# Three sweeps of a recurrent convolution handed over: ScalarE fills PSUM and copies out, VectorE splits, GpSimd rests

## The chip, the core and the metric

The kernel runs on one core of a Trainium2 chip. The metric is device time in microseconds (us) of one execution, as the median of several runs. The core has TensorE (in the profile PE for matmuls, PEld for weight loads), VectorE (DVE), ScalarE (ACT), GpSimd (POOL) and SyncE (SP), which here issues all DMAs. Each engine works off its own list of instructions in order and waits on semaphores that other engines or DMAs raise. Matmuls write to PSUM; the other tensors of the sweeps lie in SBUF.

## The reference

An image x of 4 x 48 x 256 x 256 goes through four layers. Layers 1 and 2, cut down here, are sweeps: a line of the image is the line of the input plus a one-dimensional convolution (5 taps, 48 to 48 channels) of the line computed just before it.

```python
def step(w, b):
    def f(carry, inp):
        nxt = inp + _conv1d(carry, w, b)
        return (nxt, nxt)
    return f
xs = jnp.moveaxis(x, 2, 0)
d0 = xs[0]
_, d_rest = jax.lax.scan(step(down_w, down_b), d0, xs[1:])
D = jnp.concatenate([d0[None], d_rest], 0)
...
_, u_rest = jax.lax.scan(step(down_w, down_b), u0, seq)
...
_, r_rest = jax.lax.scan(step(right_w, right_b), r0, ws[1:])
...
_, l_rest = jax.lax.scan(step(left_w, left_b), l0, R[Ww - 2::-1])
```

Each layer has four sweeps one after the other: down over 256 rows, up over 255, right over 256 columns, left over 255. The input of a layer is normalized by groups of channels, and its output is added to that input. Layer 0 is an attention over channels, layer 3 a gated convolution with a filter in the frequency domain.

## The kernel before, in words

Each layer is two phases, `down_up_phase` and `right_left_phase`, with names that begin with `du_` and `rl_` in the profile. A line holds 4 images of 256 pixels; even and odd pixels lie on 2 x 48 = 96 partitions, so that a line is 96 x 512 numbers. It is computed in two halves of 256 numbers, the chains c = 0 and 1. Sixteen lines are a block, and a sweep has 16 blocks (NB).

The arithmetic is float32 made of two parts: a line is split into a high part (`high`, rounded to the matmul's type) and a low part (`low`, the remainder). The convolution of one half line is nine matmuls (L276): three shifts, each of high weights by high part, low weights by high part, high weights by low part. They sum in PSUM in one of four places (`sums`, DEPTH = 4). `high` and `low` are rings of two lines. The next line's matmuls of a chain wait for the high part of that chain (`rounded`), and the last three of them for its low part (`rest`).

In the down, up and right sweeps VectorE's `add` takes the matmuls' sum from PSUM and the input line, and writes the new line twice: L323 adds into `high`, L324 adds into the tile of results (`lines` or `state`). The remainder, line minus high part, is made by GpSimd (`take_rest`, L334) and for one image of chain 0 by VectorE (L327). Before the first line, its matmuls run on zeros.

In the left sweep (`filled_back`) the work is shared in another way. ScalarE copies the input line into PSUM (`fill`, L640) two lines ahead, TensorE adds its matmuls onto it (`start=False`), VectorE casts the sum into `high` (L341) and subtracts for `low` (L343, both in `split`), and ScalarE copies the sum out (`keep_state`, L647). GpSimd adds the residual (L733), VectorE takes statistics (L139), and in layer 2 ScalarE also repacks results for layer 3 (L658).

ScalarE's other work in `down_up_phase`: in the down sweep it normalizes each loaded block in place, one activation of 96 x 2048 numbers for each of the four images (L446), as soon as the load has landed. In the up sweep it copies each finished line from `state` into the result tile `wide` (L439), each number of a run of 8 with a stride.

SyncE's order in the down sweep: it issues the loads of blocks 0 and 1 into the two tiles `wide` (L382). For each block n it then waits until both chains have finished the last line of block n (`hold_stepped`), issues the load of block n+2 in two parts, and right after it the store of the lines of block n (L385). The right sweep goes in the same order.

Of the kernel before, what the change touches and what calls it, by code (L numbers as in the profile page):

```python
# [26 lines left out]
BLK = 16  # L27
# [186 lines left out]
STEPS = 2 * H - 1  # L214


class Chain:
# [6 lines left out]
    def __init__(self, nc, ph):  # L224
        self.nc, self.ph = nc, ph
        self.high = ph.sb("high", [C2 + 1, RING, B, PITCH], F32R)
        self.low = ph.sb("low", [C2 + 1, RING, B, PITCH], F32R)
        self.sums = [ph.ps(f"sum{k}", (128, 1024)) for k in range(DEPTH)]
        self.cleared, self.flagged = ph.sem("cleared"), ph.sem("flagged")
# [3 lines left out]
        self.stepped = [ph.sem(f"stepped{c}") for c in range(CHAINS)]  # L233
        self.rest = [ph.sem(f"rest{c}") for c in range(CHAINS)]
        self.half_rest = ph.sem("half_rest")
# [27 lines left out]
    def conv(self, pe, t, r, c, taps, filled=False, first=False, after_plain=True):  # L263
# [5 lines left out]
        for w, x in ((w_high, self.high), (w_low, self.high), (w_high, self.low)):  # L269
            if x is self.low and not first:  # L270
                pe.wait_ge(self.rest[c], t)
                if c == 0 and after_plain:
                    pe.wait_ge(self.half_rest, t)
            for k in range(3):
# [3 lines left out]
                                           start=(n == 0 and not filled), stop=(n == 8),  # L278
                                           skip_group_check=filled)
# [3 lines left out]
    def plain_there(self, pe, taps):  # L283
        pe.wait_ge(self.cleared, 4)
        for r in range(BLK):
            if r == RING:
                pe.wait_ge(self.flagged, 1)
            for c in range(CHAINS):
                self.conv(pe, r, r, c, taps, first=(r == 0))
        with pe.Fori(1, NB) as i:  # L290
            for r in range(BLK):
                for c in range(CHAINS):
                    self.conv(pe, BLK * i + r, r, c, taps)

    def plain_back(self, pe, taps):
        with pe.Fori(0, NB - 1) as i:
            for r in range(BLK):
                for c in range(CHAINS):
                    self.conv(pe, H + BLK * i + r, r, c, taps)
        for r in range(BLK - 1):  # L300
            for c in range(CHAINS):
                self.conv(pe, H + BLK * (NB - 1) + r, r, c, taps)

    def filled_back(self, pe, taps):

        def step(t, r, first=False):
            pe.wait_ge(self.filled, t - TURN)
            for c in range(CHAINS):
                self.conv(pe, t, r, c, taps, filled=True, after_plain=first)

        for r in range(BLK):
            step(H + r, r, first=(r == 0))
        with pe.Fori(1, NB - 1) as i:
            for r in range(BLK):
                step(H + BLK * i + r, r)
        for r in range(BLK - 1):
            step(H + BLK * (NB - 1) + r, r)

    def add(self, dve, t, r, c, row_in, row_out, view):

        dve.wait_ge(self.conved[c], t + 1)
        total = view(self.half_line(r, c).rearrange("p (b n) -> p b n", b=2))
        self.nc.vector.tensor_tensor(view(self.high_of(r, 2 * c, 2)), total, row_in, ALU.add).then_inc(self.rounded[c], 1)  # L323
        self.nc.vector.tensor_tensor(view(row_out), total, row_in, ALU.add).then_inc(self.stepped[c], 1)  # L324
        if c == 0:
            dve.wait_ge(self.stepped[0], t + 1)
            self.nc.vector.tensor_tensor(self.low_of(r, 1, 1), row_out[:, 1:2, :], self.high_of(r, 1, 1), ALU.subtract)\  # L327
                .then_inc(self.half_rest, 1)

    def take_rest(self, pool, t, r, c, state):  # L330

        pool.wait_ge(self.stepped[c], t + 1)
        nb = 1 if c == 0 else 2
        self.nc.gpsimd.tensor_tensor(self.low_of(r, 2 * c, nb), state[:, 0:nb], self.high_of(r, 2 * c, nb), ALU.subtract)\  # L334
            .then_inc(self.rest[c], 1)
# [10 lines left out]
    def hold_stepped(self, eng, count):  # L346
        for c in range(CHAINS):
            self.ph.hold(eng, self.stepped[c], count)
# [9 lines left out]

def down_up_phase(nc, src_name, src, taps, scale, shift, down, dst):
# [4 lines left out]
    with Phase(nc, "du") as ph:  # L364
        wide = [ph.sb(f"wide{k}", [C2, TILE]) for k in range(2)]
        lines = [ph.sb(f"lines{k}", [C2, BLK, B, PAIRS]) for k in range(2)]
        state = ph.sb("state", [C2, DEPTH, B, PAIRS])
        keep = ph.sb("keep", [C2, B, PAIRS])
# [5 lines left out]
        normed, placed, kept = ph.sem("normed"), ph.sem("placed"), ph.sem("kept")  # L374
# [4 lines left out]
        def _(sp):  # L379
# [7 lines left out]
            def load_back(i, k):  # L387

                m = 2 * i + k
                ch.hold_stepped(sp, H + BLK - 2 + BLK * m)  # L390
# [4 lines left out]
            def store_back(i, k):  # L395
                m = 2 * i + k
                ph.hold(sp, placed, BLK * m + BLK)
# [12 lines left out]
            sp.wait_ge(kept, 1)  # L410
# [10 lines left out]
        def _(act):  # L421
            def result(k, r):
                return step_view(wide[k][:, :], False, BLK - 1 - r, 0, B)

            def back(i, first=False):
                for k in range(2):
                    m = 2 * i + k
                    if not first:
                        act.wait_ge(back_out[k], 64 * i)
                    for r in range(BLK):  # L430
                        for c in range(CHAINS):
                            act.wait_ge(ch.stepped[c], H + BLK * m + r)
                        if first and k == 0 and r == 0:
                            nc.scalar.copy(keep[:, :, :], lines[1][:, BLK - 1])
                            nc.scalar.copy(result(0, 0), by_sub_block(lines[1][:, BLK - 1])).then_inc(placed, 1)
                            act.wait_ge(placed, 1)
                            act.sem_inc(kept, 1)
                        else:
                            nc.scalar.copy(result(k, r), by_sub_block(state[:, (TURN + r) % DEPTH])).then_inc(placed, 1)  # L439

            with act.Fori(0, NB // 2) as i:
                for k in range(2):
                    act.wait_ge(loaded[k], PARTS_IN * i + PARTS_IN)
                    v = wide[k][:, :].rearrange("p (k b s) -> p k b s", b=B, s=SUB)
                    for b in range(B):
                        nc.scalar.activation(v[:, :, b], v[:, :, b], ACT.Identity, bias=shift[:, b:b + 1],  # L446
                                             scale=scale[:, b:b + 1]).then_inc(normed, 1)
            back(0, first=True)
            with act.Fori(1, NB // 2) as i:
                back(i)  # L450

        @block.tensor
        def _(pe):
            ch.plain_there(pe, taps)
            ch.plain_back(pe, taps)

        @block.vector
        def _(dve):
            def there(i, first=False):
                for k in range(2):  # L460
                    n = 2 * i + k
                    if not first:
                        dve.wait_ge(stored[k], 16 * i)
                    for r in range(BLK):
                        for c in range(CHAINS):
                            if r == 0:
                                dve.wait_ge(normed, B * n + 2 * c + 2)
                            ch.add(dve, BLK * n + r, r, c, step_view(wide[k][:, :], True, r, 2 * c, 2),
                                   lines[k][:, r, 2 * c:2 * c + 2, :], by_sub_block)

            def back(i, first=False, last=False):
                for k in range(2):
                    m = 2 * i + k
                    for r in range(BLK):
                        if first and k == 0 and r == 0:
                            continue
                        if r == BLK - 1 and not (first and k == 0) and not (last and k == 1):
                            dve.wait_ge(back_in[k], 32 * i + 32 * k)
                        if last and k == 1 and r == BLK - 1:
                            row = keep  # L480
                        elif r == BLK - 1:
                            row = lines[k][:, BLK - 1]
                        else:
                            row = lines[1 - k][:, BLK - 2 - r]
                        slot = (TURN + r) % DEPTH
                        for c in range(CHAINS):
                            if c == 0 and not (first and k == 0 and r <= DEPTH):
                                dve.wait_ge(placed, BLK * m + r - DEPTH + 1)
                            ch.add(dve, TURN + BLK * m + r, TURN + r, c, row[:, 2 * c:2 * c + 2, :],
                                   state[:, slot, 2 * c:2 * c + 2, :], by_column)  # L490

            there(0, first=True)
# [1730 lines left out]
```

## Time and profile before

| | us |
|---|---|
| median of 3 runs (9957.05 to 9973.75) | 9957.96 |
| profiled execution, its own time | 9970.61 |
| its span, first to last instruction | 9968.8 |
| down, up, right, left sweep of layer 1 | 573.6, 563.6, 566.2, 556.6 |

The span is one execution's, so durations of the trace are summed against 9970.61 us, and a difference found there is carried to the median. The stretches of the sweeps are read from the timeline: each begins with the first instruction by which VectorE (ScalarE at the left sweep) takes up a line of that sweep. Busy time of TensorE in the profile has matmul ends that are modelled, and a matmul's row of x3 stands for three that follow each other. "PEclk" is TensorE's granted clock as a share of full speed; it has two levels here, 0.5 and 1.0, so a mean between them is a mix in time.

### The profile page before, as it was taken

The page shows a single profiled execution, that of the slowest core. Times are in us where ns is not written, and L with a number is a line of the kernel's source. Part 1 is how long each engine was busy: PE and PEld are TensorE (multiplying, and loading weights), DVE is VectorE, ACT ScalarE, POOL GpSimd, SP SyncE. Part 2 cuts the span into 40 slices and gives each one's busy share as a digit, 9 for nine tenths or more (in the row PEclk, how much of TensorE's full clock was granted, in tenths as well). Part 3 has the DMA queues.
Part 4 walks back from the last instruction along what each step waited for, and adds up shares of the span by engine and source line. Part 5 has one row for each costly group of instructions (what it writes and reads, how often), then busy time and mean ns, then how long its engine had stood idle before and what let it go on. Part 6 is the DMA issues. An engine that isn't in the chain of part 4 may idle for free. (4 is left out here: it accounts for less than half of the span.)

```text
span 9968.8 us, 201048 instructions
## 1 busy us (share of the span) xinstructions
PE 9312.1 (93%) x67960; PEld 8648.4 (87%) x67960; DVE 7567.0 (76%) x17507; ACT 3297.2 (33%) x3571; POOL 4818.1 (48%) x4443
## 2 busy tenths in 40 slices
PE   5999789997999899997999989988599999999989
PEld 5999756667999899997999989988599999999954
DVE  7778256556888688997888868878698888889954
ACT  2332145542235400343225510277433333333300
POOL 3555134334555455775555545656355454545500
PEclk9999699998999999998999999999799999999999
DMA  6553068777855555676875555599688888888879
GB/s 195 172 172 118 13 167 201 196 187 137 177 139 178 168 173 179 206 266 154 178 150 161 178 161 177 168 286 296 154 129 133 130 134 127 134 126 136 131 267 367
DMA packets 1283866, 1725.21 MB, mean 173 GB/s; under 512 B 834106, under 2 KB 1179520, under 8 KB 1208960
## 3 DMA queue, kind: packets, MB, share of 16 engines
q1 hardware_dynamic: 1283296, 1718.10, 69.1%
q8 instruction: 299, 4.90, 0.2%
q14 instruction: 271, 2.22, 0.1%
HBM read 845.92 MB, written 578.81 MB: 143 GB/s over the span
## 5 line engine op out<-in xcount | busy, mean ns | idle before, releaser
L276 PE MATMUL du_sum<-du_high,sw_down_high 96*96 96x256 f32 x6132 | 1080.4, 285 | 69.2 <-DVE du_high L323 42.2
L276 PE MATMUL du_sum<-du_low,sw_down_high 96*96 96x256 f32 x6132 | 1114.5, 290 | 0.2
L276 PE MATMUL du_sum<-du_high,sw_down_low 96*96 96x256 f32 x6132 | 1072.9, 283 | 1.0 <-issue 1.0
L733 POOL TENSOR_TENSOR rl_wide<-rl_wide,rl_state 96x512 f32<-96x512 f32 x510 | 843.9, 1655 | 384.3 <-ACT rl_state L647 384.3
L1816 PE MATMUL gf_four<-gf_full_high,l_w_hid_full_high 128*128 128x256 f32 x3072 | 884.4, 288 | 51.5 <-DMA gf_left<-gf_full_high 46.1
L971 POOL TENSOR_TENSOR gf_full_low<-gf_sums,gf_full_high 96x2080 fp32r<-96x2080 f32 x128 | 596.0, 4656 | 613.4 <-DVE gf_hid_a L1900 608.4
L276 PEld LDWEIGHTS du_sum<-du_high,sw_down_high 96*96 96x96 f32 x6132 | 824.5, 163 | 77.3 <-DVE du_high L323 44.1
L334 POOL TENSOR_TENSOR du_low<-du_lines,du_high 96x128 fp32r<-96x128 f32 (+1 forms) x1024 | 617.1, 603 | 563.2 <-DVE du_lines L324 563.2
L334 POOL TENSOR_TENSOR rl_low<-rl_lines,rl_high 96x128 fp32r<-96x128 f32 (+1 forms) x1024 | 616.8, 602 | 535.9 <-DVE rl_lines L324 535.9
L1816 PE MATMUL gf_four<-gf_full_low,l_w_hid_full_high 128*128 128x256 f32 x3072 | 869.8, 283 | 4.6 <-DMA gf_left<-gf_full_low 4.6
L1816 PE MATMUL gf_four<-gf_full_high,l_w_hid_full_low 128*128 128x256 f32 x3072 | 873.3, 284 | 0.0
L1816 PE MATMUL gf_four<-gf_left,l_w_hid_left_twice 128*128 128x256 f32 x3072 | 871.2, 284 | 0.0
L1816 PE MATMUL gf_four<-gf_left,l_w_hid_left_low 128*128 128x256 f32 x3072 | 869.8, 283 | 0.0
L334 POOL TENSOR_TENSOR du_low<-du_state,du_high 96x128 fp32r<-96x128 f32 x1020 | 615.4, 603 | 518.6 <-DVE du_state L324 518.6
L965 POOL TENSOR_TENSOR gf_sums<-gf_block 96x520 f32<-96x520 f32 x512 | 602.7, 1207 | 525.7 <-DVE gf_hid_a L1900 517.9
L276 PEld LDWEIGHTS du_sum<-du_high,sw_down_low 96*96 96x96 f32 x6132 | 827.7, 163 | 1.1 <-issue 1.1
L276 PEld LDWEIGHTS du_sum<-du_low,sw_down_high 96*96 96x96 f32 x6132 | 792.4, 163 | 37.1 <-issue 1.1
L439 ACT COPY du_wide<-du_state 96x512 f32<-96x512 f32 x510 | 624.0, 1224 | 508.8 <-DVE du_state L324 508.8
L1282 POOL TENSOR_TENSOR co_low<-co_raw,co_high 128x2880 fp32r<-128x2880 f32 x64 | 510.7, 7979 | 526.7 <-ACT co_high L1274 526.7
L640 ACT COPY rl_sum<-rl_lines 96x512 f32<-96x512 f32 x510 | 326.6, 641 | 1198.7 <-DVE rl_lines L324 1198.7
L1300 PE MATMUL co_x_rest<-co_high,co_pair 128*96 128x432 f32 x2048 | 709.4, 360 | 0.0
L971 POOL TENSOR_TENSOR va_full_low<-va_block,va_full_high 96x1300 fp32r<-96x1300 f32 x128 | 384.7, 3021 | 565.9 <-ACT va_full_high L921 565.9
(230 smaller groups left out, 25450.3 us busy)
## 6 DMA issues: line engine op xcount, KB each, us to landing
co_raw<-in_x_chunks SPq DMA_DIRECT2D x64, 1728.0 KB, 7.0
du_wide<-x SPq DMA_DIRECT2D x64, 1536.0 KB, 20.8
up<-du_wide SPq DMA_DIRECT2D x128, 768.0 KB, 12.3
down<-du_lines SPq DMA_DIRECT2D x28, 3072.0 KB, 27.4
right<-rl_lines SPq DMA_DIRECT2D x28, 3072.0 KB, 17.2
rl_wide<-up SPq DMA_DIRECT2D x64, 1024.0 KB, 10.5
rl_wide<-x SPq DMA_DIRECT2D x32, 2048.0 KB, 16.2
x<-rl_wide SPq DMA_DIRECT2D x32, 2048.0 KB, 10.8
```

Source lines behind the costliest of these rows:

```text
L276: mm = self.nc.tensor.matmul(self.half_line(r, c), w[0:kk, k, :], x[0:kk, (r - 1) % RING, 2 * c:2 * c + 2, k:k + PAIRS], start=(n == 0 and ...
L334: self.nc.gpsimd.tensor_tensor(self.low_of(r, 2 * c, nb), state[:, 0:nb], self.high_of(r, 2 * c, nb), ALU.subtract)\
L439: nc.scalar.copy(result(k, r), by_sub_block(state[:, (TURN + r) % DEPTH])).then_inc(placed, 1)
L640: nc.scalar.copy(ch.line(t), lines[n % 2][:, at].rearrange("p b n -> p (b n)")).then_inc(ch.filled, 1)
L733: nc.gpsimd.tensor_tensor(at, at, by_sub_block(row), ALU.add).then_inc(placed, 1)
L965: last = g.tensor_tensor(self.sums4[:, 4 * t:4 * t + 4, :], d[x], d[y], op)
L971: g.tensor_tensor(self.full["low"][u % self.slots][0:C2, :, :], rows, self.full["high"][u % self.slots][0:C2, :, :], ALU.subtract).then_in ...
L1282: nc.gpsimd.tensor_tensor(low[n % SPLITS][:, :, :], raw[n % RAW_TILES][:, 1:NR, :], high[n % SPLITS][:, 1:NR, :], ALU.subtract)\
L1300: nc.tensor.matmul(s[0:C2, 0:REACH * (hi - lo)], w, high[:, y:y + REACH, lo:hi], start=begin and at == a, stop=end and at == a + 1)
L1816: mm = nc.tensor.matmul(four[tile][t // 2][:, (t % 2) * HN:(t % 2 + 1) * HN], w[0:k, t, 128 * tile:128 * tile + 128], px[0:k, 4 * t + 2 * ...
```

## The change

In all sweeps a line now goes the way of the left sweep. TensorE waits for a fill of every line, the matmuls never start a sum afresh (`start=False`), and eight matmuls on zeros ahead of the first fill (`prime`) set up the four places in PSUM. VectorE's work is `split` for both chains, in one loop per sweep. GpSimd only clears at a phase's start, and adds the residual in the left sweep. ScalarE fills two lines ahead (AHEAD_FILL) and copies out with `keep`: to `lines` in the down and right sweeps, in the up sweep with the stride straight into the result tile, so that `state` goes there. The four activations that normalize a block stand in the down sweep between the copies of the block before, at its lines 5, 8, 11 and 13 (NORM_AT); the first of them waits for the load. SyncE issues a load when the last line of a block is filled, and the store only when it is copied out.

```diff
+    def prime(self, pe, taps):
+
+        pe.wait_ge(self.cleared, 4)
+        for r in range(DEPTH):
+            for c in range(CHAINS):
+                mm = self.nc.tensor.matmul(self.half_line(r, c), taps[0][0:C2, 0, :],
+                                           self.high[0:C2, RING - 1, 2 * c:2 * c + 2, 0:PAIRS], start=True, stop=True)
+            mm.then_inc(self.primed, 1)
...
-                                           start=(n == 0 and not filled), stop=(n == 8),
-                                           skip_group_check=filled)
+                                           start=False, stop=(n == 8), skip_group_check=True)
...
+    def conv_line(self, pe, t, r, taps, first=False):
+        pe.wait_ge(self.filled, t + 1)
+        for c in range(CHAINS):
+            self.conv(pe, t, r, c, taps, first)
...
+    def fill(self, act, t, r, row, first=False):
+
+        if not first:
+            act.wait_ge(self.copied, t - DEPTH + 1)
+        self.nc.scalar.copy(row[0](self.line(r).rearrange("p (b n) -> p b n", b=B)), row[1]).then_inc(self.filled, 1)
+
+    def keep(self, act, t, r, row):
+
+        for c in range(CHAINS):
+            act.wait_ge(self.rest[c], t + 1)
+        self.nc.scalar.copy(row[1], row[0](self.line(r).rearrange("p (b n) -> p b n", b=B))).then_inc(self.copied, 1)
...
+    def split_line(self, dve, t, r):
         for c in range(CHAINS):
-            self.ph.hold(eng, self.stepped[c], count)
+            self.split(dve, t, r, c)
...
+NORM_AT = (5, 8, 11, 13)
...
             with sp.Fori(0, LAST // 2) as i:
                 for k in range(2):
-                    ch.hold_stepped(sp, BLK * (2 * i + k) + BLK)
+                    ph.hold(sp, ch.filled, BLK * (2 * i + k) + BLK)
                     load(2 * i + k + 2, k)
+                    ph.hold(sp, ch.copied, BLK * (2 * i + k) + BLK)
                     store(2 * i + k, k)
...
+            def norm(i, k, b):
+
+                if b == 0:
+                    act.wait_ge(loaded[k], PARTS_IN * i + PARTS_IN)
...
+            def there(i, first=False, last=False):
+
+                for k in range(2):
+                    for r in range(BLK):
+                        if r in NORM_AT and not (last and k == 1):
+                            norm(i + k, 1 - k, NORM_AT.index(r))
...
+                        r_in = r + AHEAD_FILL
+                        fill_there(i + (BLK * k + r_in) // (2 * BLK), (k + r_in // BLK) % 2, r_in % BLK,
+                                   first=(first and k == 0 and r_in < DEPTH))
+                        keep_there(i, k, r, first)
...
+            def keep_back(i, k, r, first):
+                if r == 0 and not first:
+                    act.wait_ge(back_out[k], 64 * i)
+                ch.keep(act, TURN + BLK * (2 * i + k) + r, TURN + r, (by_sub_block, result(k, r)))
...
+            for b in range(B):
+                norm(0, 0, b)
+            act.wait_ge(ch.primed, DEPTH)
+            for r in range(AHEAD_FILL):
+                fill_there(0, 0, r, first=True)
...
         @block.vector
...
+            with dve.Fori(0, NB) as i:
+                for r in range(BLK):
+                    ch.split_line(dve, BLK * i + r, r)
...
         @block.gpsimd
         def _(pool):
             ch.clear(pool)
-            with pool.Fori(0, NB // 2) as i:
-                for k in range(2):
-                    for r in range(BLK):
-                        for c in range(CHAINS):
-                            ch.take_rest(pool, BLK * (2 * i + k) + r, r, c, lines[k][:, r, 2 * c:2 * c + 2, :])
```

ScalarE in the loop of the down sweep, before: this is the whole loop body for two blocks. A row "ISA" is a wait on a semaphore; `du_wide` is the loaded block.

```order
L441 ISA
L446 ACTIVATE du_wide<-du_wide,all_shift,all_scale 96x32x64 x4
L443 ISA
L446 ACTIVATE du_wide<-du_wide,all_shift,all_scale 96x32x64 x4
L441 REGISTER_ALU
L441 COMPARE_AND_BRANCH
```

ScalarE at the same place now, around line 5 of a block: L413 is the wait for the load, L313 and L319 are the waits of a fill (L314) and of a copy-out (L320).

```order
L319 ISA x2
L320 COPY du_lines<-du_sum 96x512
L413 ISA
L415 ACTIVATE du_wide<-du_wide,all_shift,all_scale 96x32x64
L313 ISA
L314 COPY du_sum<-du_wide 96x512
```

The activations moved from a loop of their own into the row of copies, and the wait for the load stands ahead of the fill of line 7.

SyncE in the loop of the down sweep, before: L74 is `hold`, the wait for the last line of the block; L382 is the load, L385 the store.

```order
L74 ISA
L382 ISA
L382 DMA du_wide<-x 48x32x256
L382 ISA
L382 DMA du_wide<-x 48x32x256
L385 ISA
L385 DMA down<-du_lines 96x8192
```

SyncE at the same place now: the load is L369, the store L372.

```order
L369 ISA
L369 DMA du_wide<-x 48x32x256
L369 ISA
L369 DMA du_wide<-x 48x32x256
L74 ISA
L372 ISA
L372 DMA down<-du_lines 96x8192
```

A second wait (L74), for the copy-out of the block's last line, came between the load and the store.

## Rows read from the trace of the kernel before

**Rows 1.** The page, engines: busy us (share of the span) x instructions.

```profile
PE 9312.1 (93%) x67960; PEld 8648.4 (87%) x67960; DVE 7567.0 (76%) x17507; ACT 3297.2 (33%) x3571; POOL 4818.1 (48%) x4443
```

**Rows 2.** Stretches: down, up, right, left of layer 1; columns in the first line.

```profile
core 0: us, PE busy (x) PEld busy (x) DVE busy (x) ACT busy (x) POOL busy (x), PEclk, DMA share, GB/s
2298.70:2872.30 573.60, 570.10 (x4608) 558.89 (x4608) 458.46 (x1280) 126.67 (x64) 308.56 (x512) 0.99 0.75 158
2872.30:3435.90 563.60, 563.01 (x4569) 552.26 (x4569) 453.80 (x1272) 310.27 (x254) 306.47 (x508) 1.00 0.52 162
3471.40:4037.60 566.20, 565.70 (x4579) 555.35 (x4580) 456.30 (x1275) 0.00 (x0) 306.38 (x509) 0.99 0.56 172
4040.40:4597.00 556.60, 556.45 (x4581) 556.02 (x4579) 531.06 (x1255) 271.74 (x506) 422.17 (x256) 1.00 0.73 244
```

**Rows 3.** Timeline, left sweep of layer 1: start, duration, engine, line, instruction, [idle before].

```profile
4130.91 0.53 PE L276 MATMUL rl_sum<-rl_high,sw_left_high 96*96 96x256 f32 x3
4131.11 0.42 DVE L341 CAST rl_high<-rl_sum 96x256 fp32r<-96x256 f32 x1
...
4131.57 0.42 DVE L343 TENSOR_TENSOR rl_low<-rl_sum,rl_high 96x256 fp32r<-96x256 f32 x1
...
4132.06 0.59 ACT L647 COPY rl_state<-rl_sum 96x512 f32<-96x512 f32 x1 [1.11 <-DVE rl_low L343]
...
4132.55 0.59 ACT L640 COPY rl_sum<-rl_lines 96x512 f32<-96x512 f32 x1
...
4133.10 0.53 PE L276 MATMUL rl_sum<-rl_high,sw_left_high 96*96 96x256 f32 x3
```

**Rows 4.** Instructions by line, whole run: count, busy us, mean ns, idle before it.

```profile
L334 POOL TENSOR_TENSOR du_low<-du_state,du_high 96x128 fp32r<-96x128 f32 x1020 | 615.4, 603 | 518.6 <-DVE du_state L324 518.6
...
L439 ACT COPY du_wide<-du_state 96x512 f32<-96x512 f32 x510 | 624.0, 1224 | 508.8 <-DVE du_state L324 508.8
...
L323 DVE TENSOR_TENSOR du_high<-du_sum,du_lines 96x256 fp32r<-96x256 f32 x1016 | 427.4, 421 | 205.1 <-PE du_sum L276 182.5 <-ACTq L437 3.7
```

**Rows 5.** Timeline of ScalarE in both down sweeps, then VectorE's first and last addition.

```profile
2294.59 8.05 ACT L446 ACTIVATE du_wide<-du_wide,all_shift,all_scale 96x2048 f32<-96x2048 f32 x4 [31.34 <-DMA du_wide<-x]
2314.94 8.07 ACT L446 ACTIVATE du_wide<-du_wide,all_shift,all_scale 96x2048 f32<-96x2048 f32 x4 [12.30 <-DMA du_wide<-x]
...
4790.56 8.07 ACT L446 ACTIVATE du_wide<-du_wide,all_shift,all_scale 96x2048 f32<-96x2048 f32 x4 [27.41 <-DMA du_wide<-x]
...
L323 DVE TENSOR_TENSOR du_high<-du_sum,du_wide x1024: 409/421/423, 2298.7 to 5228.8; 96x256 fp32r<-96x256 f32 x171
```

**Rows 6.** Timeline, down sweep of layer 2: a block's last addition and the load's issue.

```profile
4768.35 0.41 DVE L324 TENSOR_TENSOR du_lines<-du_sum,du_wide 96x256 f32<-96x256 f32 x1
...
4769.01 1.20 SPq L382 DMA_DIRECT2D du_wide<-x  x2
```

**Rows 7.** Timeline, left sweep of layer 2: waits of ScalarE and TensorE.

```profile
6496.14 0.60 PE L276 MATMUL rl_sum<-rl_high,sw_left_high 96*96 96x256 f32 x3 [2.41 <-ACT rl_sum L640]
6513.18 0.95 PE L276 MATMUL rl_sum<-rl_high,sw_left_high 96*96 96x256 f32 x3 [8.10 <-ACT rl_sum L640]
...
6557.52 1.06 ACT L658 COPY rl_px<-rl_wide 96x512 f32<-96x512 f32 x1 [6.87 <-DMA patches<-rl_px]
...
6559.20 0.95 PE L276 MATMUL rl_sum<-rl_high,sw_left_high 96*96 96x256 f32 x3 [6.18 <-ACT rl_sum L640]
```

**Rows 8.** Stretches of 5 us in the same sweep; PEclk is third from the end.

```profile
6495.00:6500.00 5.00, 3.86 (x32) 3.86 (x33) 2.46 (x7) 5.00 (x8) 3.03 (x2) 1.00 0.92 167
...
6515.00:6520.00 5.00, 5.00 (x29) 5.00 (x29) 3.08 (x7) 3.79 (x7) 2.76 (x3) 0.61 0.97 375
...
6560.00:6565.00 5.00, 5.00 (x32) 5.00 (x32) 2.42 (x6) 3.78 (x7) 2.76 (x3) 0.68 0.96 354
```

**Rows 9.** Stretches while a block loads in the down sweep; DMA share, GB/s last.

```profile
2772.00:2776.00 4.00, 4.00 (x35) 3.97 (x34) 3.20 (x10) 0.00 (x0) 2.34 (x4) 1.00 1.14 127
...
2780.00:2784.00 4.00, 4.00 (x35) 3.92 (x34) 3.43 (x10) 0.00 (x0) 2.23 (x4) 1.00 1.13 213
```

More of the change, by code:

```diff
@@ L214 @@
 STEPS = 2 * H - 1
+AHEAD_FILL = 2
 class Chain:
@@ new lines, in fill_back @@
+            def fill_back(i, k, r, first=True, last=False):
+                if first and k == 0 and r == 1:
+                    act.wait_ge(ch.copied, TURN - 1)
+                if r == BLK - 1 and not (first and k == 0) and not (last and k == 1):
+                    act.wait_ge(back_in[k], 32 * i + 32 * k)
+                if last and k == 1 and r == BLK - 1:
+                    row = last_line
+                elif r == BLK - 1:
+                    row = lines[k][:, BLK - 1]
+                else:
+                    row = lines[1 - k][:, BLK - 2 - r]
+                ch.fill(act, TURN + BLK * (2 * i + k) + r, TURN + r, (by_column, row[:, :, :]))
@@ L441, in _ @@
-            with act.Fori(0, NB // 2) as i:
-                for k in range(2):
[L443 to L447, printed above, removed]
+                            act.wait_ge(ch.copied, H)
@@ new lines, in back @@
+                            nc.scalar.copy(last_line[:, :, :], lines[1][:, BLK - 1]).then_inc(turned, 1)
+                            nc.scalar.copy(result(0, 0), by_sub_block(lines[1][:, BLK - 1])).then_inc(turned, 1)
+                            act.wait_ge(turned, 2)
+                            continue
+                        r_in = r + AHEAD_FILL
+                        k_in, i_in = (k + r_in // BLK) % 2, i + (BLK * k + r_in) // (2 * BLK)
+                        if not (last and k == 1 and r_in >= BLK):
+                            fill_back(i_in, k_in, r_in % BLK, first and not (k == 1 and r_in >= BLK), last)
@@ L450, in _ @@
                 back(i)
+            back(NB // 2 - 1, last=True)
         @block.tensor
         def _(pe):
-            ch.plain_there(pe, taps)
-            ch.plain_back(pe, taps)
+            ch.there(pe, taps)
+            ch.back(pe, taps)
         @block.vector
         def _(dve):
[L459 to L490, printed above, removed]
@@ L492, in _ @@
-            there(0, first=True)
-            with dve.Fori(1, NB // 2) as i:
-                there(i)
-            dve.wait_ge(kept, 1)
-            back(0, first=True)
-            with dve.Fori(1, NB // 2 - 1) as i:
-                back(i)
-            back(NB // 2 - 1, last=True)
+            with dve.Fori(0, NB) as i:
+                for r in range(BLK):
+                    ch.split_line(dve, BLK * i + r, r)
+            with dve.Fori(0, NB - 1) as i:
+                for r in range(BLK):
+                    ch.split_line(dve, H + BLK * i + r, r)
@@ L642, in keep_state, with keep_back @@
-            def keep_state(t):
-                for c in range(CHAINS):
-                    act.wait_ge(ch.rest[c], t + 1)
+                ch.fill(act, t, t, (by_column, lines[n % 2][:, at]))
+            def keep_back(t):
                 if t - TURN > DEPTH:
                     act.wait_ge(placed, t - TURN - DEPTH + 1)
-                nc.scalar.copy(state[:, t % DEPTH].rearrange("p b n -> p (b n)"), ch.line(t)).then_inc(ch.copied, 1)
+                ch.keep(act, t, t, (by_column, state[:, t % DEPTH]))
@@ L660, in repack @@
                     ins_.then_inc(px_made, 1)
-            fill(H)
-            fill(H + 1)
+            act.wait_ge(ch.primed, DEPTH)
+            for r in range(AHEAD_FILL):
+                fill_there(0, 0, r, first=True)
+            there(0, first=True)
+            with act.Fori(1, NB // 2 - 1) as i:
+                there(i)
+            there(NB // 2 - 1, last=True)
             for t in range(H, STEPS):
-                if t + 2 < STEPS:
-                    fill(t + 2)
-                keep_state(t)
+                if t + AHEAD_FILL < STEPS:
+                    fill_back(t + AHEAD_FILL)
+                keep_back(t)
                 n = t - TURN - BLK - REPACK_FROM
@@ L708, in back @@
                         measure(m - d, n, tile_of(d))
-            there(0, first=True)
-            with dve.Fori(1, NB // 2) as i:
-                there(i)
+            with dve.Fori(0, NB) as i:
+                for r in range(BLK):
+                    ch.split_line(dve, BLK * i + r, r)
             back(0, None, start=1)
```

178 lines of the change are left out of this document (70 added, 108 removed).

## The prediction

> **What bounds the kernel now.** I read the page's engine shares first: TensorE (PE) is busy 93% of the span, ScalarE (ACT) 33% [rows 1]. So the question is what TensorE waits for inside the sweeps. I then read the table by stretch, one row for each of the four kinds of sweep [rows 2]. Four sweeps of two layers, some 256 lines each, are what the change touches; nothing else in the program is edited. In the stretches of the down, up and right sweeps TensorE is busy to within 0 to 3.5 us: 563.6 us for the 255 lines of the up sweep are 2.210 us a line, 566.2 for 256 of the right sweep 2.212. The left sweep already has the form that the change gives to the others (ScalarE fills PSUM and copies out, VectorE casts and subtracts), and there 556.6 us for 255 lines are 2.183. In it the 18 matmuls of a line follow each other without a gap. So TensorE is the bound before and after, the remainders of GpSimd cost 0.027 us a line and no more, and everything else hangs on whether ScalarE, which now stands in every line's path, is ever late.
>
> **One line in the new form** is read from the timeline of the left sweep [rows 3]. A line's first matmul starts at 4130.91. The remainder of the line before it is ready at 4131.99 (4131.57 + 0.42), its copy-out starts at 4132.06, the fill of a line two ahead of the one running at 4132.55, which takes 0.59; the next line starts at 4133.10. I call the stretch of ScalarE's queue from one fill to the next a turn: the turn of line t begins 1.64 us after line t starts on TensorE, and holds the fill of line t+2 and then the copy-out of line t. Without anything else the fill is done at 1.64 + 0.59 = 2.23, and line t+2 starts at 2 x 2.185 = 4.37. ScalarE has 2.14 us of lead.
>
> **The change part by part.**
>
> Remainders: 3068 GpSimd instructions of 0.60 us (three groups of 1024, 1024 and 1020, one shown [rows 4]) go, and so do VectorE's two additions for each chain with its share of the remainder; cast and subtract of 0.42 us each come in [rows 3]. Both lay beside TensorE's work but for 0.027 us a line. Gain: 0.027 x (256 + 255 + 256) x 2 = 41 us.
>
> Copies of the down and right sweeps: fill and copy-out, 0.59 + 0.58 us of ScalarE against 2.185 a line. Hidden by the matmuls. The fill reads the line in runs of 8 numbers, which no row of these copies shows. From below it is 0.59, as a plain fill; from above 1.22, as the strided copy L439 [rows 4]. I take 0.59, since L439 strides each number on the side it writes, and here runs of 8 are only read; the other end is a rival below.
>
> Up sweep: the copy-out now writes straight into the result tile, strided as L439 does, so 1.22 [rows 4], and the fill 0.59: 1.81 of 2.185 us. The turn ends at 1.15 + 1.22 + 0.59 = 2.96, before 4.37. Nothing. Were the copy 1.6 us or more, it would be ScalarE that sets the line. At the turn from down to up VectorE's 3.7 us of waiting for ScalarE [rows 4] go, as two lines are filled ahead.
>
> Phase starts: before, the first line's matmuls ran on zeros ahead of the data, and VectorE started after two of the four normalizations, at 2298.7, the first of them at 2294.59 [rows 5]. Now all four (8.07 us) and one fill come first, 8.66 instead of 4.1, so 4.5 us later, and then 18 matmuls that nothing hides, 2.2 us at the left sweep's pace and 4.4 at half of it. The right sweep pays one fill and these matmuls. I take 6.7 + 2.8 us per layer, 19 us in all; 28 at the low clock. The eight matmuls that set up PSUM run while the first load is in flight.
>
> **The normalization in the down sweep** is the large term. Before, ScalarE had nothing else to do there: it waited for a load and ran four activations of 2.02 us, far from any path. Now they stand in its queue ahead of the fills, in the turns of lines 5, 8, 11 and 13 of the block before, and the first of them waits for the load. Behind it in the queue stand the fills, TensorE waits for the fills, VectorE for TensorE. One activation alone fits: 1.64 + 2.02 + 0.59 = 4.25 < 4.37, by 0.12 us. The wait does not. SyncE issues the load of a block when the last line of two blocks earlier is filled. That fill stands in the turn of line 13, behind the fourth activation, and ends 4.25 us after line 13 starts. From the releasing instruction to the issue I take 0.25 us (4768.35 + 0.41 to 4769.01, [rows 6]), so the issue is at 4.50. From the issue to the start of the normalization before were 21.55 us (4769.01 to 4790.56 [rows 5, 6]); the other blocks lie at 21.4 to 22.3. So the data is there at 26.05. The turn of line 5 of the next block, eight lines on, comes at 8 x 2.185 + 1.64 = 19.12. ScalarE waits 6.9 us, then normalizes (2.02) and fills (0.59): line 7 starts at 28.7 instead of 10 x 2.185 = 21.85. TensorE idles 6.9 us. The very pattern is in the trace: in the left sweep of layer 2 a copy of ScalarE waited 6.87 us for a DMA, with a fill behind it, and TensorE idled 6.18 us for that fill [rows 7].
>
> Then the clock. After the idle time of 6.18 us that ended at 6559.20, the granted clock of 6560 to 6565 was 0.68, that is 3.2 us at the lower of the two levels (1.2 GHz), to 6563.2: 4.0 us of work at half pace, 2.0 lost. After one of 8.10 us that ended at 6513.18 it stayed low to about 6518.9, 2.85 lost [rows 7, 8]. For 6.9 I interpolate: 2.3. The bounds are 0 and 2.85: a gap of 2.41 us there left the clock at 1.00 [rows 7, 8], so that a gap alone does not say it.
>
> Blocks: the first two loads are issued at the phase start, and the second landed 20.35 us after the first [rows 5], before line 5 of block 0 ends its turn. Loads 2 to 15 stall: 14 a layer, 28 in all. 28 x (6.9 + 2.3) = 258 us.
>
> The store of the down line block is issued after the copy-out instead of with the load, some 4 us later; its next use is two blocks on, which leaves it some 70 us. The same move in the right sweep has no activation behind it: a load is issued 17 lines, 37 us, before its first fill. GpSimd's absence frees nothing that anyone waits for.
>
> Sum: -41 - 4 + 19 + 258 = +232 us on the profiled execution's 9970.6 us, which gives 10,202. That execution lies 12.6 us above the median of the runs, 9957.96; on the median the sum gives 10,190.
>
> **The rivals.**
>
> *The load comes in time.* If it lands within 14.6 us (4.50 to 19.12) no turn waits, and what is left is -41 - 4 + 19 = -26: 9932 us, faster. The point from which it decides is thus 14.6 us, and each microsecond short of it costs 28. For it: the store no longer follows the load at once, and late in the load, when both were in flight, the rate was 213 GB/s [rows 9]. Against it: with the load alone the engines moved 127 GB/s at a full busy share [rows 9], and at the phase start the second load took 20.35 us with no store behind it [rows 5]. The Trainium skill, DMA: Bandwidth & Descriptors, section Bandwidth, measured 341 GB/s for 1 MB and 425 for 16 MB; by that my estimate for these 3 MB would be some 9 us and this rival the result. The trace here shows less than half that rate, and it decides. Chance 0.10.
>
> *The clock holds.* TensorE idles as said but comes back at full speed: 28 x 6.9 = 193, so -26 + 193 = +167, 10,125 us. For it the 2.41 us gap; against it the gaps of 6.18 and 8.10 [rows 7, 8]. Chance 0.14.
>
> *The fills are slow.* If reading in runs of 8 costs what L439's strided write does, 1.22, each activation makes its fill end at 1.64 + 2.02 + 1.22 = 4.88, 0.5 us late: 3 x 30 x 0.5 = 46 us for lines 8, 11 and 13, and 0.63 x 28 = 18 on the waits. +64: 10,254 us. Chance 0.10.
>
> That the change doesn't do what it says is out: the order shows the activations between the copies, with one wait ahead of the first.
>
> **How the numbers follow.** The forecast, stall with clock loss, has 0.62, the clock rival 0.14, slow fills 0.10, the load in time 0.10, and 0.04 is left for what I have not seen. The time is the forecast's, 10,190. The range takes in the clock rival with a somewhat shorter wait (10,100, which is 0.9 us less on each of 28) and the slow fills (10,260), and leaves out the load in time and the rest. A difference of 0.2%, 20 us, is about what a measurement of this kernel can tell from none. Faster by more: the load in time, most of it, 0.07. Within: 0.05. Slower: 0.88.
>
> **What would show it.** In the trace after, the down sweeps should take some 700 us instead of 574, with 14 blocks of 44 us, each with one idle time of TensorE of 6 to 7 us released by ScalarE's fill, ahead of it an activation that waited about as long for the load, and a granted clock of 0.5 for some us after. Up and right should run at 2.185 us a line. I am wrong if the load lands sooner than 20 us, if the activation finds it there, or if up or right show ScalarE ahead of TensorE's idle time.

## The result and the profile after

The changed kernel takes 10,181.98 us (median of 4 runs, 10,178.17 to 10,192.39) against 9965.85 us of the kernel before, timed with it: a ratio of 1.0219 (95% interval 1.0206 to 1.0231), 216 us more. The forecast was 10,190 us.

The engines' shares on the page of the kernel after, as in [rows 1]:

```profile
PE 9338.5 (92%) x67992; PEld 8735.4 (86%) x67992; DVE 7417.6 (73%) x15973; ACT 4606.9 (45%) x6129; POOL 2965.2 (29%) x1375
```

ScalarE has gained 1310 us of work and GpSimd lost 1853, VectorE 149. No engine is fuller than TensorE, whose busy time grew by 26 us only, and yet the time went up by 216, so TensorE has to be waiting. The table by stretch of the kernel after shows where. The stretches are those of [rows 2], but the down sweep begins with the first activation and each other one with ScalarE's first copy-out:

```profile
core 0: us, PE busy (x) PEld busy (x) DVE busy (x) ACT busy (x) POOL busy (x), PEclk, DMA share, GB/s
2271.10:2975.80 704.70, 602.40 (x4643) 598.62 (x4644) 433.24 (x1030) 401.26 (x581) 0.53 (x1) 0.89 0.61 129
2975.80:3527.90 552.10, 551.13 (x4558) 550.83 (x4556) 426.91 (x1015) 423.05 (x507) 0.00 (x0) 1.00 0.56 165
3567.50:4126.10 558.60, 558.45 (x4593) 558.22 (x4592) 429.24 (x1020) 272.82 (x509) 0.00 (x0) 1.00 0.57 174
4128.70:4684.10 555.40, 554.38 (x4564) 554.03 (x4562) 530.21 (x1253) 271.39 (x506) 419.96 (x254) 1.00 0.72 239
```

All of the loss is in the down sweep: 704.7 us, with TensorE busy for 602.4 and at a mean clock of 0.89. Between the same two instructions (first activation, first copy into the result tile of the up sweep) the kernel before took 579.6 us, from 2294.59 to 2874.2. That is 125 us a layer. The up sweep, first to last copy, is shorter by 11: 552.1 us instead of 563.2, these instructions of the kernel before being:

```profile
L439 ACT COPY du_wide<-du_state x255: 1112/1223/1270, 2874.2 to 3437.4; 96x512 f32<-96x512 f32 x128
```

Inside the down sweep the timeline of the kernel after, ScalarE and TensorE around one block's first activation, reads as the prediction's working does (start, duration, engine, line, in brackets the idle time before and who ended it):

```profile
2468.57 2.09 ACT L415 ACTIVATE du_wide<-du_wide,all_shift,all_scale 96x2048 f32<-96x2048 f32 x1 [7.00 <-DMA du_wide<-x]
2470.57 0.57 ACT L314 COPY du_sum<-du_wide 96x512 f32<-96x512 f32 x1
2471.08 0.57 ACT L320 COPY du_lines<-du_sum 96x512 f32<-96x512 f32 x1
2471.27 0.95 PE L282 MATMUL du_sum<-du_high,sw_down_high 96*96 96x256 f32 x3 [6.86 <-ACT du_sum L314]
```

ScalarE waits 7.00 us for the load with the fill (L314) behind it, and TensorE is idle for 6.86 us until that fill. All 14 waits of this sweep lie between 6.43 and 7.23 us. SyncE's timeline gives the load and the period:

```profile
2446.79 1.15 SPq L369 DMA_DIRECT2D du_wide<-x  x2
2450.89 5.74 SPq L372 DMA_DIRECT2D down<-du_lines  x1
2491.15 1.14 SPq L369 DMA_DIRECT2D du_wide<-x  x2
```

From the issue at 2446.79 to the activation at 2468.57 are 21.8 us, as before in [rows 5] and [rows 6], although the store now follows 4.1 us later. A block takes 44.36 us (2446.79 to 2491.15) where sixteen lines at the up sweep's pace would take 34.8. The clock after the idle time, in stretches of 5 us:

```profile
2460.00:2465.00 5.00, 4.41 (x37) 4.17 (x35) 3.89 (x10) 0.58 (x1) 0.00 (x0) 1.00 1.12 201
2465.00:2470.00 5.00, 0.00 (x0) 0.00 (x0) 0.32 (x1) 1.43 (x1) 0.00 (x0) 0.63 1.16 348
2470.00:2475.00 5.00, 3.73 (x17) 3.73 (x18) 0.84 (x2) 3.14 (x6) 0.00 (x0) 0.50 0.89 380
2475.00:2480.00 5.00, 5.00 (x37) 5.00 (x37) 3.21 (x8) 3.63 (x5) 0.00 (x0) 0.85 0.00 0
```

The granted clock falls during the idle time and stays at the lower level until about 2476.5, 5.2 us after TensorE has gone on. TensorE's rows show what that costs (a row of x3 is three matmuls):

```profile
2472.66 0.84 PE L282 MATMUL du_sum<-du_low,sw_down_high 96*96 96x256 f32 x3
2473.30 0.84 PE L282 MATMUL du_sum<-du_high,sw_down_high 96*96 96x256 f32 x3
...
2477.26 0.53 PE L282 MATMUL du_sum<-du_high,sw_down_low 96*96 96x256 f32 x3
2477.62 0.53 PE L282 MATMUL du_sum<-du_low,sw_down_high 96*96 96x256 f32 x3
```

Three matmuls start every 0.64 us at the lower level and every 0.36 us at the upper one. The eight rows of these 5.2 us would have taken 2.9, so some 2.3 us are lost. Over all 28 waits of the two layers the low stretch lasts 3.7 to 6.1 us, 5.5 in the mean, and costs 2.4 us in the mean.

Outside of the two layers nothing was edited, yet the two profiled executions differ there too (the first activation of the sweeps stands at 2294.59 before and at 2271.10 after). So whole spans are not compared to the last few us here, but sweeps between like instructions.

### The profile page after: what moved, and what is told of

Read it like the earlier page. It is cut to its first block and busy times, and to the rows that moved or that the text cites. A ratio compares the mean times of both kernels' runs of the same rounds, so it can differ in the third digit from the quotient of the medians.

```text
span 10180.7 us, 200614 instructions
## 1 busy us (share of the span) xinstructions
PE 9338.5 (92%) x67992; PEld 8735.4 (86%) x67992; DVE 7417.6 (73%) x15973; ACT 4606.9 (45%) x6129; POOL 2965.2 (29%) x1375
## 5 line engine op out<-in xcount | busy, mean ns | idle before, releaser
L326 DVE CAST du_high<-du_sum 96x256 fp32r<-96x256 f32 x2044 | 860.5, 421 | 771.3 <-PE du_sum L282 771.3
L282 PE MATMUL du_sum<-du_high,sw_down_high 96*96 96x256 f32 x6132 | 1110.4, 291 | 239.6 <-ACT du_sum L314 239.5
L326 DVE CAST rl_high<-rl_sum 96x256 fp32r<-96x256 f32 x2044 | 852.4, 417 | 422.1 <-PE rl_sum L282 421.7
L282 PE MATMUL du_sum<-du_high,sw_down_low 96*96 96x256 f32 x6132 | 1100.4, 289 | 0.0
L282 PEld LDWEIGHTS du_sum<-du_high,sw_down_high 96*96 96x96 f32 x6132 | 851.8, 168 | 248.0 <-issue 194.8
L328 DVE TENSOR_TENSOR rl_low<-rl_sum,rl_high 96x256 fp32r<-96x256 f32 x2044 | 860.1, 421 | 70.1
L328 DVE TENSOR_TENSOR du_low<-du_sum,du_high 96x256 fp32r<-96x256 f32 x2044 | 859.8, 421 | 69.9
L282 PEld LDWEIGHTS du_sum<-du_low,sw_down_high 96*96 96x96 f32 x6132 | 852.3, 168 | 0.0
L320 ACT COPY du_wide<-du_sum 96x512 f32<-96x512 f32 x510 | 603.4, 1183 | 258.3 <-DVE du_low L328 258.3
L1829 ACT ACTIVATE gf_gelu_c<-gf_x_c 64x512 f32<-64x512 f32 x256 | 161.4, 631 | 1193.0 <-DVE gf_x_c L1884 1193.0
```

The source lines that it names most:

```text
L282: mm = self.nc.tensor.matmul(self.half_line(r, c), w[0:kk, k, :], x[0:kk, (r - 1) % RING, 2 * c:2 * c + 2, k:k + PAIRS], start=False, stop ...
L320: self.nc.scalar.copy(row[1], row[0](self.line(r).rearrange("p (b n) -> p b n", b=B))).then_inc(self.copied, 1)
L326: self.nc.vector.tensor_copy(self.high_of(r, 2 * c, 2), total).then_inc(self.rounded[c], 1)
L328: self.nc.vector.tensor_tensor(self.low_of(r, 2 * c, 2), total, self.high_of(r, 2 * c, 2), ALU.subtract)\
L1829: nc.scalar.activation(gelu_c[h % 2][64:128, :, :], x_c[h % 2][0:64, :, :], ACT.Gelu).then_inc(gelued, 1)
```

## Experiments

The theory is the forecast's: the first activation stands in ScalarE's queue before its load has landed, the fills behind it come late, TensorE idles, and its clock falls. Against it stand: that the activations' own time in the queue makes the fills late, wherever they stand; that the clock costs nothing of its own; and for the small terms, that GpSimd's work slowed other engines, and that a sweep's start is set by the load alone.

### Activations later

```diff
-NORM_AT = (5, 8, 11, 13)
+NORM_AT = (8, 10, 12, 14)
```

> The changed kernel with the four activations at lines 8, 10, 12 and 14 of a block in place of 5, 8, 11 and 13. Theory (the place of the wait): the load then has 11 lines and no wait is left, so the 28 idle times of TensorE and the low clock behind them go, 28 x 9.5 = 266 us: about 9916 us, 0.5% under the kernel before, with blocks of 34.9 us in the down sweep. Rival (the activations' own time): four activations of 2.02 us two lines apart crowd the fills more than before, so the down sweep keeps most of its loss: 10,100 us or more.

Measured: 9928.73 us, ratio 0.9969 (0.9957 to 0.9981) to the kernel before. The same four activations, closer together, in the same queue, cost 253 us less. In the groups by line of this kernel ScalarE's wait for loads is down to the two phase starts:

```profile
L415 ACT ACTIVATE du_wide<-du_wide,all_shift,all_scale 96x2048 f32<-96x2048 f32 x128 | 268.1, 2099 | 64.2 <-DMA du_wide<-x 64.2
L282 PE MATMUL du_sum<-du_high,sw_down_high 96*96 96x256 f32 x6132 | 1081.6, 285 | 51.4 <-ACT du_sum L314 51.2
```

In the changed kernel the same two groups were

```profile
L415 ACT ACTIVATE du_wide<-du_wide,all_shift,all_scale 96x2048 f32<-96x2048 f32 x128 | 267.8, 2096 | 255.8 <-DMA du_wide<-x 255.8
L282 PE MATMUL du_sum<-du_high,sw_down_high 96*96 96x256 f32 x6132 | 1110.4, 291 | 239.6 <-ACT du_sum L314 239.5
```

so 239.5 - 51.2 = 188 us of TensorE's idle time were these waits, 6.7 us for each of 28. Blocks came out at 35.1 to 35.2 us, not at 34.9. That much of the rival is so, and the trace shows the place: with the fourth activation at line 14, the fill behind it is that of the next block's first line, which waits until the activation has ended.

```profile
2457.92 2.10 ACT L415 ACTIVATE du_wide<-du_wide,all_shift,all_scale 96x2048 f32<-96x2048 f32 x1
...
2460.15 0.59 ACT L314 COPY du_sum<-du_wide 96x512 f32<-96x512 f32 x1
...
2460.86 0.36 PEld L282 LDWEIGHTS du_sum<-du_high,sw_down_high 96*96 96x96 f32 x3 [0.24 <-issue]
```

The fill starts 2.23 us after the activation does, where others start 2.00 after theirs, and TensorE's weight load comes 0.24 us late, once a block. The margin is thin in another way too: from a load's issue to the first activation the turns leave 22.6 us here, and in the changed kernel the loads needed 21.2 to 22.1. One activation of the 28 still waited, 0.04 us.

### Half of each load

```diff
-            def load(n, k):
-                for d, tile in row_parts(src_name, src, n, wide[k][:, :]):
+            def load(n, k, parts=1):
+                for d, tile in row_parts(src_name, src, n, wide[k][:, :])[:parts]:
...
-                    act.wait_ge(loaded[k], PARTS_IN * i + PARTS_IN)
+                    act.wait_ge(loaded[k], 16 * i + 32)
```

> The changed kernel with the activations where they are, but from block 2 on only the first of a block's two load parts is issued in the down sweep (half the data is left out). Theory: the part lands some 11 to 14 us after its issue, within the 14.6 us that there are, and the wait goes without moving any instruction of ScalarE: about 9916 to 9930 us. Rival (the activations or the copies are what makes TensorE wait): the time stays near 10,180 us.

Half of each block's input is left out here, so the results are not those of the sweeps; the instructions of the engines are. Measured: 9930.22 us, ratio 0.9964 (0.9954 to 0.9974). Nothing in ScalarE's order was touched, with the activations at 5, 8, 11 and 13, and the loss went all the same. Its group of activations:

```profile
L415 ACT ACTIVATE du_wide<-du_wide,all_shift,all_scale 96x2048 f32<-96x2048 f32 x128 | 268.0, 2098 | 63.6 <-DMA du_wide<-x 63.6
```

Blocks took 34.90 us, the sum of sixteen lines at full pace. So four activations of 2.10 us cost TensorE nothing when the data is there, as the prediction's 0.12 us of margin had it, and the whole loss is the lateness of the load: (1.0219 - 0.9964) x 9965.85 = 254 us, 9.1 us for each of 28 waits.

### TensorE kept busy in the waits

```diff
+                if warm and r == 7:
+                    pe.wait_ge(self.copied, BLK * i + 5)
+                    for n in range(warm):
+                        mm = self.nc.tensor.matmul(self.sums[0][0:C2, 0:ROW // 2], taps[0][0:C2, 0, :],
+                                                   self.high[0:C2, 1, 0:2, 0:PAIRS], start=True, stop=True)
+                    mm.then_inc(self.warmed, 1)
                 self.conv_line(pe, BLK * i + r, r, taps)
...
+                        if r_in == 8 and not (first and k == 0) and not (last and k == 1):
+                            act.wait_ge(ch.warmed, 2 * i + k)
```

> The changed kernel with 50 more matmuls on TensorE ahead of line 7 of blocks 1 to 14 in the down sweep, into an unused part of PSUM, some 6.1 us of work that lies in the idle time of 6.8 us. Theory (each idle time costs a second time, through the clock): the granted clock stays at 1.0 and blocks fall from 44.3 to 41.6 us, 28 x 2.7 = 76 us in all: about 10,106 us. Rival (the clock costs nothing that would not be lost anyway): 10,180 us or more, as the added matmuls can only delay line 7.

The added matmuls write beside the sums of the down sweep in PSUM, and those sums do not come out as they should; why was not looked into. The work is otherwise the kernel's. Measured: 10,122.11 us, ratio 1.0169 (1.0153 to 1.0184), 60 us less than the changed kernel by the medians and 50 by the ratios, where 76 were expected. ScalarE's wait is the same, TensorE's idle time is filled:

```profile
2464.32 6.16 PE L305 MATMUL du_sum<-du_high,sw_down_high 96*96 96x256 f32 x50
...
2468.42 2.10 ACT L424 ACTIVATE du_wide<-du_wide,all_shift,all_scale 96x2048 f32<-96x2048 f32 x1 [6.78 <-DMA du_wide<-x]
2470.42 0.58 ACT L323 COPY du_sum<-du_wide 96x512 f32<-96x512 f32 x1
...
2471.13 0.60 PE L283 MATMUL du_sum<-du_high,sw_down_high 96*96 96x256 f32 x3 [0.65 <-ACT du_sum L323]
```

and the clock, in the stretches that follow, stays up, as it does in the whole down sweep of layer 1 (1.00 from 2285 to 2944):

```profile
2465.00:2470.00 5.00, 5.00 (x44) 5.00 (x43) 0.39 (x1) 1.58 (x1) 0.00 (x0) 1.00 1.21 393
2470.00:2475.00 5.00, 4.35 (x36) 4.12 (x35) 2.01 (x5) 3.51 (x8) 0.00 (x0) 1.00 0.75 321
2475.00:2480.00 5.00, 5.00 (x43) 5.00 (x42) 3.88 (x10) 4.62 (x7) 0.00 (x0) 1.00 0.00 0
```

Blocks took 41.4 to 42.6 us, 41.8 in the mean, instead of 44.3. A kernel that does 1400 matmuls more is faster: the second price of an idle time is shown apart from the first, some 2.4 us by the blocks, 2.1 by the medians and 1.8 by the ratios.

### Activations earlier

```diff
-NORM_AT = (5, 8, 11, 13)
+NORM_AT = (3, 6, 9, 12)
```

> The changed kernel with the activations at lines 3, 6, 9 and 12. Theory: the first wait moves two lines ahead (4.4 us less for the load), the load's issue moves ahead by 1.2 us as no activation stands in the turn of line 13, so each of the 28 waits grows by 3.2 us: +90 us, about 10,270 us, blocks of 47.5 us. Rival (the place of the wait doesn't matter, the activations' time does): the same four activations cost the same, 10,180 us.

Measured: 10,281.89 us, ratio 1.0321 (1.0305 to 1.0336), 100 us over the changed kernel. The waits grew by some 3.1 us each, blocks to 47.3 to 48.1. One pair from its timeline, of a later block:

```profile
2523.12 2.09 ACT L415 ACTIVATE du_wide<-du_wide,all_shift,all_scale 96x2048 f32<-96x2048 f32 x1 [9.71 <-DMA du_wide<-x]
...
2525.82 0.95 PE L282 MATMUL du_sum<-du_high,sw_down_high 96*96 96x256 f32 x3 [9.57 <-ACT du_sum L314]
```

The loss follows the place of the wait, in both directions. TensorE's idle time in this group grew from 239.6 to 327.6 us, by 88, which is the price of 28 us for each microsecond that the prediction gave; the time grew by 100, so some 12 us lie elsewhere, and the clock was low for longer (0.945 in the mean, 0.950 in the changed kernel).

### A short first line

On top of the first experiment, the first line of the down and right sweeps gets 2 matmuls on zeros instead of 18.

```diff
         for w, x in ((w_high, self.high), (w_low, self.high), (w_high, self.low)):
+            if first and x is not self.low:
+                n += 3
+                continue
...
             for k in range(3):
+                if first and k < 2:
+                    n += 1
+                    continue
```

> The kernel of the first experiment (activations at lines 8, 10, 12, 14), in which the first line of the down and right sweeps is given 2 matmuls on zeros in place of 18 (they add zeros to the fill, so nothing is left out of the sums). Theory (the start of a sweep pays for 18 matmuls that nothing hides): 16 x 0.243 = 3.9 us go at each of the four starts at the low clock, and half of that comes back if the clock rises as much later: 8 to 16 us less than 9929, and the time from the last copy of the up sweep to the first of the right sweep falls from 39.6 to about 36 us. Rival (the start is set by the load and the fill): 9929 and 39.6 us as before.

Measured: 9912.13 us, ratio 0.9950 (0.9936 to 0.9963). The interval just overlaps that of the first experiment, so the times alone do not settle it. First and last start of ScalarE's copies out, in the up sweep and the right sweep of layer 1 (median duration in the middle):

```profile
L326 ACT COPY du_wide<-du_sum x255: 1068/1180/1207, 2848.4 to 3400.5; 96x512 f32<-96x512 f32 x128
L326 ACT COPY rl_lines<-rl_sum x256: 581/582/583, 3437.8 to 3997.1; 96x512 f32<-96x512 f32 x128
```

From the last of one to the first of the other are 37.3 us. In the changed kernel it was 39.6, and in the first experiment, on which this one builds, 40.3, by these rows:

```profile
L320 ACT COPY du_wide<-du_sum x255: 1068/1182/1197, 2852.0 to 3406.6; 96x512 f32<-96x512 f32 x128
...
L320 ACT COPY rl_lines<-rl_sum x256: 581/582/583, 3446.9 to 4005.7; 96x512 f32<-96x512 f32 x128
```

The start does pay for the zeros, 2 to 3 us of it, less than the 3.6 expected. But most of that is given back in the lines behind it. From the up sweep's last copy to the left sweep's first are 599.2 and 600.4 us in the two layers, against 601.6 and 600.6 in the first experiment; from the first activation to the up sweep's first copy 577.1 and 577.0, against 578.3 and 577.6. The four starts together are 4.4 us shorter, under the 8 to 16 expected. Most of what else parts the two profiled executions (24 us) lies outside the sweeps, so the 17 us between the medians are not shown to be the short line's.

### GpSimd as busy as before

On top of the first experiment, GpSimd subtracts tensors of zeros that nobody reads, as often and as large as its remainders of the down and up sweeps were.

```diff
+    def idle_work(self, pool, t, c):
+        nb = 1 if c == 0 else 2
+        pool.wait_ge(self.rest[c], t + 1)
+        pool.wait_ge(self.spared, 2 * t + c + 2)
+        self.nc.gpsimd.tensor_tensor(self.spare[2][:, 2 * c:2 * c + nb], self.spare[0][:, 2 * c:2 * c + nb],
+                                     self.spare[1][:, 2 * c:2 * c + nb], ALU.subtract).then_inc(self.spared, 1)
```

> The kernel of the first experiment with GpSimd given as many subtractions as it had in the down and up sweeps of the kernel before, of the same sizes, on tensors of zeros that nobody reads, each released by the remainder of its chain. Theory (TensorE's lines got shorter because the low part is ready earlier; GpSimd's work in itself costs nothing): 9929 us, up sweep of 552 to 555 us. Rival (GpSimd's operations slow VectorE or ScalarE by sharing access to SBUF): the up sweep goes back towards 563 us and the down sweep with it, some 11 us a sweep, 40 us in all: about 9970 us.

Measured: 9924.56 us, ratio 0.9959 (0.9945 to 0.9972). The instructions run, 1022 a layer, and the up sweep keeps its shorter time:

```profile
L326 POOL TENSOR_TENSOR du_spare<-du_spare x1022: 451/595/749, 2289.7 to 3407.1; 96x128 f32<-96x128 f32 x171
L320 ACT COPY du_wide<-du_sum x255: 1076/1194/1221, 2854.9 to 3407.1; 96x512 f32<-96x512 f32 x128
```

552.2 us from first to last copy, as in the changed kernel (the first experiment took 554.6 in layer 1 and 552.1 in layer 2). GpSimd's silence is not what made the lines shorter. What is left is that the low part no longer passes through GpSimd. It was not tried by itself, but the trace of the kernel before shows a wait at that place: in its up sweep the weight load for a low part starts as GpSimd's remainder ends (3000.55 + 0.69), and such weight loads sat idle for 37.1 us in the down and up sweeps of both layers, 0.036 us a line. These rows are of the kernel before:

```profile
3000.55 0.69 POOL L334 TENSOR_TENSOR du_low<-du_state,du_high 96x256 fp32r<-96x256 f32 x1 [0.62 <-DVE du_state L324]
...
3001.29 0.36 PEld L276 LDWEIGHTS du_sum<-du_low,sw_down_high 96*96 96x96 f32 x3
...
L276 PEld LDWEIGHTS du_sum<-du_low,sw_down_high 96*96 96x96 f32 x6132 | 792.4, 163 | 37.1 <-issue 1.1
```

and in this experiment the idle time is 0.4 us:

```profile
L282 PEld LDWEIGHTS du_sum<-du_low,sw_down_high 96*96 96x96 f32 x6132 | 830.0, 163 | 0.4 <-issue 0.4
```

## Why the prediction was right

**The wait.** It was worked out as 6.9 us of TensorE's idle time at 28 places and came out as 6.7. Its parts hold: turns as in [rows 3], 21.2 to 22.1 us from issue to activation, the fill late by as much as ScalarE waited. The second and fourth experiments change the load and the place alone, and the first takes the wait away; all three moved the time nearly as worked out (9930 us for 9916 to 9930, 10,282 for 10,270, 9929 for 9916).

**The clock.** That it would fall held at every one of the 28 places, and the rival, that it holds, is refuted. The size of 2.3 us a wait came out as 2.4 in the trace and 1.8 to 2.4 in the third experiment, but two errors in it cancel, so that is luck. The prediction interpolated 4.6 us at the lower level between two gaps [rows 7, 8] and counted half of it as lost. The low stretch lasted 5.5 us in the mean, and 0.43 of it was lost, not half, as three matmuls take 0.64 us there against 0.36.

**The load in time** was a rival at 9932 us. The load did not land sooner with the store moved away from it, but the number stands in another sense: where the wait was taken away the kernel came to 9929 and 9930 us, which is the sum of the other terms. The bandwidth that the Trainium skill gives (DMA: Bandwidth & Descriptors, Bandwidth) would have made it the result; here 3 MB took 21.2 to 22.1 us from issue to use, not the 9 of that estimate.

**The slow fills** did not come. The fill in runs of 8 takes 0.59 us, as a plain one, by its row in the kernel after:

```profile
L314 ACT COPY du_sum<-du_wide x512: 573/587/594, 2279.2 to 5438.0; 96x512 f32<-96x512 f32 x171
```

**Two small terms were mis-sized.** The lines' gain was put at 0.027 us, 41 us in all, by taking the pace of the left sweep for the new form. The up sweep after runs at 552.1 / 254 = 2.174 us a line against 563.2 / 254 = 2.217, a gain of 0.043. The right sweep has no such pace: 558.6 / 255 = 2.191 after, as slow as the left sweep's 555.4 / 254 = 2.187, although neither GpSimd nor VectorE's statistics run beside it. So the slower pace doesn't need this other work. What sets it is not known; with the same instructions the up sweep of layer 1 took 552.1 us in the changed kernel and 554.6 in the first experiment.

The start of the right sweep cost 5.2 us (39.6 for 34.4) where 2.8 was taken, since its first matmuls run at the lower clock, the end of the range that was not chosen. (The 34.4 end at VectorE's first addition, the 39.6 at ScalarE's first copy-out, so a part of the 5.2 is that step.) The start and the lines of the right sweep together, from the up sweep's last copy to the left sweep's first, are 605.1 us before and 600.8 after; the end of the 605.1 is the first start in this row of the kernel before:

```profile
L647 ACT COPY rl_state<-rl_sum x255: 582/584/587, 4042.5 to 4597.8; 96x512 f32<-96x512 f32 x128
```

By stretch, between like instructions of the two traces and for both layers, the down sweeps came to +251 us, where the prediction's terms make 258 - 14 + 13 = 257; the up sweeps to -23, where they make -14 - 4 = -18; the right sweeps to -8.5, where they make -14 + 6 = -8; the left sweeps to -1 for 0. The sum is 219 us, and 216 by the medians, instead of 232.

## What to carry to other kernels

An instruction that waits for a DMA must not stand in the queue of an engine that feeds the bound engine, unless the transfer is sure to have landed: compare the turns between its issue and its use with the time from issue to use in the old trace, not with its bytes. Here three lines later was the difference between 2.2% slower and 0.3% faster, with a margin of 0.5 us over the slowest load of the changed kernel. An idle time of TensorE should be priced with the slow work after it, here 6.7 us and then some 2.4 more.

## What was not expected of the hardware

That adding matmuls makes the kernel faster by 60 us was forecast, but not that gaps of 0.25 to 1.09 us between them and the next line would leave the granted clock at 1.00 throughout the down sweep of layer 1. The lower clock cost less than half of the time spent at it, as matmuls of 256 columns followed each other every 0.213 us there and every 0.121 us at the upper level. Whole sweeps of the new form ran at 2.174 or at 2.184 us a line (552.1 and 554.6 us for the up sweep) with the same instructions. The strided copy-out took 1.18 us from PSUM against 1.22 from SBUF [rows 4], and the plain fill of the up sweep 0.72 us instead of 0.59, which nothing waited for. GpSimd's 0.60 us subtractions beside VectorE's left VectorE's operations at 0.42 us and made ScalarE's strided copy 1.19 us instead of 1.18; the up sweep took 552.2 us with them and 552.1 without.
